# Later normalisation of output tiles, five row buffers, a split last projection, and rotation and gate products on GpSimd

### What does this kernel compute?

```python
def attn(x):                       # x: (8, 4096, 1024), 16 heads of 64
    Q, K, V = x @ Wq + bq, x @ Wk + bk, x @ Wv + bv
    Q, K = rope_pair(Q, K)         # even*cos - odd*sin, even*sin - odd*cos over all 1024 columns
    attn = softmax(causal(Q K^T) / 8)
    return (attn @ V) @ Wo + bo
x = layernorm(x + attn(x))
# the ffn takes a (2048, 1024) batch of rows with 8 experts, top 2, clipped gate and up:
#   glu = gate * sigmoid(1.702 * gate); inter = (up + 1) * glu; down projection, weighted sum
x = layernorm(x + ffn(x))
```

### What does the change do?

Four things change. The statistics, scale and final pass of an output tile move from 1, 2 and 3 slots behind its matmuls to 4, 6 and 8 (only the tiles O of chunks 3 and 35 keep the short lags), and the residual rows have five buffers in place of three: two lie in ACC, which is free when the expert rows have been stored. The last chunk's O is split: units P do 7 of the 8 contraction steps within block 35 and are added into the residual rows, and O of chunk 35 does the last one from CT on chip. The rotation (from the sixth on) and the gate products run on GpSimd, with two buffers EO; the expert bias, one run of 32 operations before, is spread over slots. The row maxima MX become bf16.

```diff
             if m >= 25:
-                longs += even([Unit("O", s - 1, qt) for qt in range(4)], 0.2, 1.0)
+                longs += even([Unit("O", s - 1, qt) for qt in range(4)], *((0.2, 1.0) if m < 31 else (0.05, 0.45)))
+            if m == 31:
+                longs += even([Unit("P", s, qt) for qt in range(4)], 0.68, 0.98)
...
-        for _ in range(8):
+        for _ in range(6):
             self.slots.append((None, []))
         for qt in range(4):
-            alone([Unit("O", 35, qt)])
-            for _ in range(3):
-                self.slots.append((None, []))
+            self.slots.append((None, [(Unit("O", 35, qt), 0, 1)]))
+            self.slots.append((None, []))
...
+def xi(o):
+    return o % 3 if o < 2 else (o - 2) % 5
...
-    EO = sb("EO", [128, 1024], BF16)
+    EOS = [sb(f"EO{i}", [128, 1024], BF16) for i in range(2)]
...
-    MX = sb("MX", [128, 3 * 128], F32)
+    MX = sb("MX", [128, 3 * 128], BF16)
...
+    XR = [XN[i][:, :] for i in range(3)] + [ACC[:, 1024 * i:1024 * (i + 1)] for i in range(2)]
...
+                elif x.kind == "O" and x.a == 35:
+                    if k == 7:
+                        i = e.matmul(aux[:, 512 * half:512 * (half + 1)], CT[(4 * 35 + 3) // 2 % 2][:, 128 * x.b:128 * (x.b + 1)],
+                                     WO[:, k, 512 * half:512 * (half + 1)], start=True, stop=True)
+                elif x.kind == "P":
+                    i = e.matmul(aux[:, 512 * half:512 * (half + 1)],
+                                 HB[:, 512 * k + 128 * x.b:512 * k + 128 * (x.b + 1)],
+                                 WO[:, k, 512 * half:512 * (half + 1)], start=(k == 0), stop=(k == 6))
...
+    def lag_o(x):
+        return (1, 2, 3, 4) if x.a in (3, 35) else (4, 6, 8, 9)
...
         if x.kind == "O":
-            dev_at.setdefault(x.slot + 1, []).append(x)
-            scale_at.setdefault(x.slot + 2, []).append(x)
-            out_at.setdefault(x.slot + 3, []).append(x)
+            dev_at.setdefault(x.slot + lag_o(x)[0], []).append(x)
+            scale_at.setdefault(x.slot + lag_o(x)[1], []).append(x)
+            out_at.setdefault(x.slot + lag_o(x)[2], []).append(x)
...
-        e.wait_ge(s_gu, 3 * x.i + 2)
-        e.tensor_scalar(U1, U1, -7.0, None, ALU.max).then_inc(s_gu, 1)
-
-    def dve_glu_tail(e, x):
+
+    def pool_glu(e, x):
+        e.wait_ge(s_gu, 2 * x.i + 2)
+        e.tensor_scalar(U1, U1, -7.0, 1.0, ALU.max, ALU.add).then_inc(s_up, 1)
         e.wait_ge(s_sg, 2 * x.i + 2)
         e.tensor_tensor(GL, SG[:, :], G1, ALU.mult).then_inc(s_gl, 1)
...
-        e.scalar_tensor_tensor(INTT[:, 256 * x.b:256 * (x.b + 1)], U1, 1.0, GL,
-                               ALU.add, ALU.mult).then_inc(s_int, 1)
+        e.wait_ge(s_up, x.i + 1)
+        e.tensor_tensor(INTT[:, 256 * x.b:256 * (x.b + 1)], U1, GL, ALU.mult).then_inc(s_int, 1)
...
+    def dve_part(e, x):
+        o = od.find[("O", 35, x.b, 0, 0)].i
+        e.wait_ge(s_u, x.u + 1)
+        e.wait_ge(s_xb, o + 1)
+        e.tensor_tensor(XR[xi(o)], AUX[x.bank][:, :], XR[xi(o)], ALU.add).then_inc(s_pa, 1)
...
             for x in rope_at.get(k, ()):          # VectorE's walk
-                dve_rope(e, x)
+                if x.rope < 5:
+                    rotate(e, x)
...
-            if x.rope > 0:
-                e.wait_ge(s_rope, 3 * x.rope - 1)
+            if x.rope > 1:
+                e.wait_ge(s_rope, 3 * x.rope - 4)
...
-        return x.slot - 12 if x.i < 5 else max(x.slot - 12, outs[x.i - 3].slot + 5)
+        y = rows_slot(x)
+        return y - 12 if x.i < 7 else max(y - 12, outs[x.i - 5].slot + lag_o(outs[x.i - 5])[3] + 1)
...
-        todo.setdefault(side + 6, []).append(("h1", 0))
+        for i in range(2 * NE):
+            todo.setdefault(side + 8 + 4 * i, []).append(("dnb", i))
...
+            for x in rope_at.get(k, ()):          # GpSimd's walk
+                if x.rope >= 5:
+                    rotate(e, x)
+            for x in tail_at.get(k, ()):
+                pool_glu(e, x)
...
+                elif x.b == 0 and x.a < 35:
+                    at(od.begin[x.a + 1] + 6, "cx", x)
                 elif x.b == 0:
-                    at(od.begin[x.a + 1] + 6, "cx", x)
+                    at(od.begin[35] + 64 + 12, "cx", x)
```

More of the change, by code:

```diff
@@ L30 @@
 class Unit:
-    PARTS = {"K": 2, "Q": 2, "Q2": 1, "V": 1, "B": 2, "O": 2, "G": 1, "D": 1, "T": 1, "S1": 1, "M": 1}
+    PARTS = {"K": 2, "Q": 2, "Q2": 1, "V": 1, "B": 2, "O": 2, "P": 2, "G": 1, "D": 1, "T": 1, "S1": 1, "M": 1}
     def __init__(self, kind, a=0, b=0, c=0, d=0):
@@ L301, in build_program @@
     TAB = [sb(f"TAB{i}", [128, 1536], BF16) for i in range(2)]
-    TABQ = sb("TABQ", [128, 768], BF16)
     P = [sb(f"P{i}", [128, 512], BF16) for i in range(3)]
-    EO = sb("EO", [128, 1024], BF16)
+    EOS = [sb(f"EO{i}", [128, 1024], BF16) for i in range(2)]
     T = sb("T", [128, 1024], BF16)
@@ L335, in build_program @@
     H1 = HB[:, 2048:4096]
+    TABQ = HB[:, 3072:3840]
     BVB, INTT, CXS = HB[:, 2048:3072], HB[:, 2048:4096], HB[:, 2048:4096]
@@ L370, in build_program @@
     s_cx = sem("cx_ld")
-    s_xn = [sem(f"xn{i}") for i in range(3)]
-    s_os = [sem(f"os{i}") for i in range(3)]
+    s_xn = [sem(f"xn{i}") for i in range(5)]
+    s_os = [sem(f"os{i}") for i in range(5)]
     s_fw = [sem(f"fw{i}") for i in range(4)]
@@ L383, in build_program @@
     s_zero, s_qz = sem("zero_strips"), sem("zero_rows_q")
+    s_pa = sem("part_added")
     s_oh, s_ln, s_lr = sem("resid"), sem("ln"), sem("ln_scale")
@@ L392, in build_program @@
     s_lse = sem("ln_sum")
-    s_lg = sem("ln_gate")
+    s_lg, s_up = sem("ln_gate"), sem("up_bounded")
     s_xb, s_dt, s_dm = sem("xbias"), sem("down_bias_part"), sem("down_bias")
@@ L420, in pe_bank @@
         elif y.kind == "G":
-            e.wait_ge(s_gu, 3 * y.i + 2)
+            e.wait_ge(s_gu, 2 * y.i + 2)
         elif y.kind == "D":
@@ L425, in pe_bank @@
             e.wait_ge(s_oh, y.i + 1)
+        elif y.kind == "P":
+            e.wait_ge(s_pa, y.i + 1)
         elif y.kind == "M":
@@ L492, in pe_waits @@
             e.wait_ge(s_wo, 16)
-        elif x.kind == "O":
+        elif x.kind == "O" and x.a == 35:
+            e.wait_ge(s_norm, 4 * 36)
+        elif x.kind in ("O", "P"):
             e.wait_ge(s_cx, 16 * (x.a - 28 + 2))
@@ L526, in pe_unit @@
             for k in range(8):
-                if (8 * half + k) * parts // 16 != part:
+                if (8 * half + k) * parts // 16 != part or (x.kind == "P" and k == 7):
                     continue
@@ L664, in dve_max, with rotate @@
             i.then_inc(s_m, 1)
-    def dve_rope(e, x):
+    def rotate(e, x):
         r = x.rope
@@ L687, in dve_rope @@
             e.wait_ge(s_rope, 3 * r)
-        even, odd = (EO[:, nq * i:nq * (i + 1)].unsqueeze(1).to_broadcast([128, 2, nq]) for i in range(2))
+        even, odd = (EOS[r % 2][:, nq * i:nq * (i + 1)].unsqueeze(1).to_broadcast([128, 2, nq]) for i in range(2))
         st2, t2 = (a[:, 0:2 * nq].rearrange("p (a c) -> p a c", a=2) for a in (st, T))
@@ L770, in dve_out @@
         o = x.i
-        xn = XN[o % 3]
+        xn = XR[xi(o)]
         e.wait_ge(s_u, x.u + 1)
-        e.wait_ge(s_xb, o + 1)
-        e.tensor_tensor(xn[:, :], AUX[x.bank][:, :], xn[:, :], ALU.add).then_inc(s_oh, 1)
+        if x.a == 35:
+            e.wait_ge(s_pa, x.b + 1)
+        else:
+            e.wait_ge(s_xb, o + 1)
+        e.tensor_tensor(xn, AUX[x.bank][:, :], xn, ALU.add).then_inc(s_oh, 1)
         e.wait_ge(s_oh, o + 1)
@@ L816, in vector_program @@
                 dve_copy(e, copy_at[k])
-            for x in tail_at.get(k, ()):
-                dve_glu_tail(e, x)
             for x in norm_at.get(k, ()):
@@ L829, in vector_program @@
                     dve_out(e, x)
+                elif x.kind == "P":
+                    dve_part(e, x)
                 elif x.kind == "B":
@@ L868, in act_unit @@
             e.wait_ge(s_u, x.u + 1)
-            if x.rope > 0:
-                e.wait_ge(s_rope, 3 * x.rope - 1)
+            if x.rope > 1:
+                e.wait_ge(s_rope, 3 * x.rope - 4)
             for half in range(2):
-                e.activation(EO[:, nq * half:nq * (half + 1)], aux[:, 512 * half:512 * half + nq], AF.Identity,
+                e.activation(EOS[x.rope % 2][:, nq * half:nq * (half + 1)], aux[:, 512 * half:512 * half + nq], AF.Identity,
                              bias=BKQ[:, col + half:col + half + 1]).then_inc(s_eo, 1)
@@ L938, in act_out @@
         else:
-            dst = XN[o % 3][:, :]
-        e.activation(dst, XN[o % 3][:, :], AF.Identity, bias=st[:, 15:16], scale=st[:, 14:15]).then_inc(s_on, 1)
+            dst = XR[xi(o)]
+        e.activation(dst, XR[xi(o)], AF.Identity, bias=st[:, 15:16], scale=st[:, 14:15]).then_inc(s_on, 1)
     def scalar_program(e):
@@ L964, in scalar_program @@
                 if part == 0:
-                    e.wait_ge(s_gu, 3 * x.i + 1)
+                    e.wait_ge(s_gu, 2 * x.i + 1)
                     if x.i > 0:
```

(63 more changed lines are left out.)

### What does the profiler show before the change?

The page is one execution under the profiler, slowest core; times in us unless marked ns, Lnnn a source line. Parts: engine busy times, 40 slices in busy tenths (PEclk is TensorE's granted clock), DMA queues, the critical chain, the costliest instruction groups (busy, mean ns, idle before and its releaser), DMA issues.

```text
span 3567.4 us, 62415 instructions; the slowest of 8 cores (3536.6 to 3567.4 us)
## 1 busy us (share of the span) xinstructions
PE 2697.4 (76%) x14400; PEld 1283.8 (36%) x14400; DVE 1964.2 (55%) x2429; ACT 1777.8 (50%) x3679; POOL 237.6 (7%) x209
## 2 busy tenths in 40 slices
PE   4257677785887877888888778888887777778885
PEld 2134344332343433433334333434343323333332
DVE  4223156564666645667666556566554666766722
ACT  1023322463555545655555556665565555555564
POOL 1000000072000000000000000000000011001001
PEclk8689899997999999999999999999998889989987
DMA  8655422323222223132222222222222121111112
GB/s 146 126 123 137 123 74 93 84 69 55 53 51 53 65 54 89 32 66 53 48 42 69 55 74 38 58 61 57 50 51 50 61 73 66 48 64 52 34 55 79
DMA packets 102555, 243.61 MB, mean 68 GB/s; under 512 B 13764, under 2 KB 63844, under 8 KB 95460
## 3 DMA queue, kind: packets, MB, share of 16 engines
q0 software_dynamic: 18864, 84.42, 14.7%
q1 hardware_dynamic: 83380, 155.19, 13.3%
HBM read 275.73 MB, written 48.38 MB: 91 GB/s over the span
## 4 chain that ended last, share of the span: by engine, by line
PE 56%; DVE 18%; issue 12%; ACT 5%; DMA 5%; POOL 2%; SPq 1%; DVEq 1%; ACTq 0%; POOLq 0%
PE CTX L599 11%; PE AUX L456 11%; PE S L580 10%; DVE MX L644 10%; PE AUX L533 8%; PE AUX L538 4%; PE AUX L551 3%; PE AUX L546 3%; ACT P L912 2%; PE AUX L557 2%; DVE CXB L703 2%; DMA KP<-ST 1%; ACT EO L872 1%; DMA q_d<-ST 1%; POOL XN L1093 1%
## 5 line engine op out<-in xcount | busy, mean ns | idle before, releaser
L644 DVE TENSOR_REDUCE MX<-AUX 128x2 f32<-128x1024 f32 (+3 forms) x1200 | 1338.1, 1137 | 712.6 <-PE AUX L456 524.7
L912 ACT ACTIVATE P<-S 128x512 bf16<-128x512 f32 (+9 forms) x2560 | 1259.2, 534 | 693.7 <-PE S L580 373.5
L599 PE MATMUL CTX<-P,VP 128*128 128x512 bf16 (+9 forms) x2560 | 918.6, 361 | 337.9 <-ACT P L912 174.7
L456 PE MATMUL AUX<-KP,QP 128*128 128x512 bf16 (+3 forms) x2400 | 727.9, 378 | 368.2 <-DVE MX L644 137.4
L580 PE MATMUL S<-QP,KP 128*128 128x512 bf16 (+9 forms) x2560 | 916.8, 362 | 3.7 <-issue 0.6
L599 PEld LDWEIGHTS CTX<-P,VP 128*128 128x128 bf16 x2560 | 254.2, 99 | 697.4 <-issue 519.2
L456 PEld LDWEIGHTS AUX<-KP,QP 128*128 128x128 bf16 x2400 | 190.1, 99 | 751.2 <-issue 706.8
L580 PEld LDWEIGHTS S<-QP,KP 128*128 128x128 bf16 x2560 | 253.7, 99 | 286.2 <-issue 70.0
L533 PE MATMUL AUX<-XT,WK 128*128 128x512 bf16 x768 | 198.9, 408 | 41.3 <-DMA XT<-x0T 37.2
L872 ACT ACTIVATE EO<-AUX,BKQ 128x512 bf16<-128x512 f32 (+1 forms) x168 | 104.7, 674 | 237.2 <-PE AUX L533 231.9
L538 PE MATMUL AUX<-WV,XT 128*128 128x256 bf16 x1536 | 193.2, 281 | 15.8 <-DVE MX L644 7.0
(11 more groups left out here) (93 smaller groups left out, 1778.8 us busy)
## 6 DMA issues: line engine op xcount, KB each, us to landing
XT<-xbf_d SPq DMA_DIRECT2D x44, 1024.0 KB, 5.3
FW<-gu POOLq DMA_DIRECT2D x64, 512.0 KB, 5.2
TAB<-tab SPq DMA_DIRECT2D x48, 384.0 KB, 6.2
FW<-dn POOLq DMA_DIRECT2D x32, 512.0 KB, 5.2
XN<-x SPq DMA_DIRECT2D x32, 512.0 KB, 4.4
out<-XN SPq DMA_DIRECT2D x32, 512.0 KB, 2.9
KP<-ST SPq DMA_DIRECT2D x192, 64.0 KB, 2.0
QP<-q_d SPq DMA_DIRECT2D x32, 260.0 KB
```

Of the source, the lines that this page charges most:

```text
L456: i = e.matmul(aux[:, 512 * hh:512 * hh + cols], qp[:, qbuf(s), h, 128 * qt:128 * (qt + 1)], kp[:, n % NSLOT, h, 0:cols], start=True, stop ...
L599: e.matmul(CTX[:, c0:nq], vp[:, n % NSLOT, kt % 4, VO[h]:VO[h] + 128], P[t % 3][:, c0:nq], start=first, stop=last).then_inc(s_pv, 1)
L644: e.tensor_reduce(mx[:, m, 2 * p:2 * p + 2, qt, c], aux[:, :].rearrange("p (b n) -> p b n", b=2)[:, :, 0:cols], axis=AX.X, op=ALU.max).the ...
L912: e.activation(P[t % 3][:, c0:nq], S2[t % 3][:, c0:nq], AF.Exp, scale=0.125).then_inc(s_exp, 1)
```

### How fast was the old version?

| what | before |
|---|---|
| time, median of three runs (lowest to highest) | 3629.66 us (3573.87 to 3736.3) |
| the profiled execution's own time, and its span | 3568.95 us, 3567.4 us |
| TensorE busy | 2697.4 us (76%) |
| VectorE busy | 1964.2 us (55%) |
| ScalarE busy | 1777.8 us (50%) |
| GpSimd busy | 237.6 us (7%) |
| TensorE busy in 900 to 2850 us / 2850 to 3525 us / the last 42 us | 1576.2 / 531.8 / 15.5 us |

### What did the forecast say?

TensorE was taken to set the pace, busy 2697 of 3567 us, idling mostly for VectorE or ScalarE. Terms of 45, 25, 40 and 20 us sum to 130, two thirds taken: 3485 us, 8 in 10 between 3400 and 3580.

### Faster or slower?

The edit saved 3.1% of the run time.

The changed kernel takes 3465.65 us (median of four runs, 3457.27 to 3643.55); the kernel before took 3601.76 us beside it (3571.54 to 3736.3). The ratio, which leaves out runs in which one die's clock was held down, is 0.9693, with a 95% interval of 0.9648 to 0.9737: about 110 us, or 3.1%, less.

The account below looks back on a forecast made before the run.

Parts of the forecast that it names:

- later normalisation of the output tiles: Output stage: normalising four to nine slots later has statistics ready when ScalarE asks for them; 40 us.
- The middle: Middle of the kernel: moving 79 rotations and the gate products to GpSimd shrinks TensorE's waits for VectorE; 45 us.
- Rotated tiles are mostly wanted a block later: Rotations on GpSimd: about 7 us each, but results are mostly needed only a block later; no separate loss counted.
- The expert bias: First gate weights: spreading the expert bias ends TensorE's 27.8 us wait for them; 25 us counted.
- the mechanism the prediction named for a slower kernel: GpSimd, some 700 us busier, returns gate products and rotations late, so VectorE and TensorE wait; about 3660 us.
- The end: Last 42 us: no context through memory, most of 15 us of matmuls moved earlier, no buffer wait; 20 us.
- The sum: Whole kernel: the terms for middle, expert bias, output stage and end add to 130 us; two thirds taken.
- The one-third discount: Whole kernel: only two thirds of the 130 us taken, since a removed wait often uncovers the next one.

### Why was the prediction right, and where its terms were off?

The main cause of the 110 us is the later normalisation of the output tiles, which is about half of the gain. With the short lags put back alone into the changed kernel, the ratio to the kernel before rises from 0.9693 to 0.9853 (1.6% of about 3570 us, 57 us; 51 us in the profiled runs), and the kernel before with the lags alone takes 0.9846 of its time. In blocks 28 to 34, where the output tiles are made, ScalarE waits 113.3 us for their statistics with the short lags and 6.0 with the long ones. All exponentials stand behind this wait on the same in-order engine, and TensorE waits 43.8 us for them instead of 5.6. The prediction counted 40 us for it, by the same mechanism; the blocks lost 43.

Point by point:

- **The middle, 45 us forecast, 58 measured** (blocks 6 to 27, 1827.7 to 1769.9). By the prediction, VectorE's copies and maxima come sooner once its rotations and gate products run on GpSimd. That mechanism was right: TensorE's waits for the context copy and the row maxima fell from 188 to 133 us there. The mis-sized step is that both moves were counted together by VectorE's load. The 79 rotations that moved, some 160 us of VectorE's work in the whole kernel, were worth 33 us here, and the gate products, about 70 us, were worth 29, each by putting it back alone. Together that is all of the 58, so nothing is left for the second EO buffer by itself or the bf16 row maxima, whose mean time did not fall (1137 ns before, 1142 after). On VectorE the gate products also idled 28 us behind ScalarE and behind each other (17.0 and 10.8), which a sum of durations leaves out.
- **"Rotated tiles are mostly wanted a block later": this step failed at the start.** A rotation takes 6.3 us on GpSimd, near the 7 forecast, but the Q2 tiles of the expert rows' attention are wanted at once. The start up to block 4 grew by 21 us, which was not in the sum. With the first 20 rotations on VectorE again, 16.6 us came back, 12.3 of them in the block in which TensorE had waited 9.87 us for the rotated queries. Of these about 9 are the later end of the rotation; the rest fits weight loads that left beside the queries' stores, which no run separates. The other 4 of the 21 us are within what the cores of one run differ by. What the rotation on GpSimd gained in the middle it mostly lost before block 6: put back on VectorE, the profiled kernel was only 11 us slower.
- **The expert bias, 25 us forecast.** Alone it is worth 26 us (298.7 to 272.6 in blocks 4 and 5). In the changed kernel 18 are left: VectorE stands 15.56 us behind a gate product that follows the bias on GpSimd, and TensorE 14.27 us behind VectorE. With the rotations put back on VectorE this wait is at most 3.2 us on any core, and the two blocks take 270.9 us instead of 280.3. This is the mechanism the prediction named for a slower kernel; it struck once, not 64 times.
- **The end, 20 us forecast, 7 measured.** After the last exponential the kernel takes 25.8 us instead of 45.4, as forecast. But the matmuls that moved into block 35 were treated as free, and the block takes 123.5 us instead of 110.9. This is work more than clock: TensorE's granted clock in the block was 0.80 to 0.94 over the eight cores, against 0.85 before, and at 0.94 it still took 119.7 us, with TensorE busy for 96.4, where the kernel with the lags alone took 101.3 at 0.95, busy for 82.2. That kernel, without the split projection, takes 101.3 and 46.3 us for the two stretches, 147.6 together; the changed one takes 149.3. The split therefore shows no gain beyond what the lags give. No run undid it alone, so that the rest of the change hides a cost there stays possible.
- **The sum.** The terms, 130 us, were right in direction; the stretches that gained brought 139 us and those that lost took 34. The one-third discount, taken because a removed wait often uncovers the next one, left 87 us, and the measured gain is about 110. It stood in for losses at the start and in block 35 that should have been terms of their own, so that the total came as near as it did is in part luck.

The clock is part of the output stage's gain, but not of the middle's, where it was 0.97 before and after. About half of what the long lags bring in blocks 28 to 34 is not idle time removed but matmuls at the higher level: the same matmuls took 481.0 us at a granted clock of 0.90 and 457.3 at 0.95.

### What carries over to other kernels?

Where an in-order engine serves a hot loop and a slow chain, put each step of the chain far enough behind its input that the engine never waits for it; here that was half of the gain and cost no buffer. Work moved to a slower engine has to be costed by who wants its result next and by what already stands in that engine's queue, tile by tile: tiles wanted a block later gained, the few wanted at once lost. Work shifted from the tail into a busy block is not free, so count both stretches.

### What was unexpected of the hardware?

- The granted clock moved with TensorE's short idle gaps. In blocks 28 to 34 it was 0.90 when TensorE waited 43.8 us, in 28 pieces of up to 4.7 us, for late exponentials, and 0.95 when it waited 5.6.
- VectorE's context multiplication, which reads two SBUF tiles, slowed from 661 to 797 ns (144 of them, 20 us) when GpSimd became busy. In the instruction records of core 4 of the changed kernel the 28 that overlapped a GpSimd operation took 1.32 us on average and the other 116 took 0.67. The row maxima, which read one PSUM tile, stayed at 1137 and 1142 ns. The Trainium skill's page "SBUF — State Buffer" (SBUF: two separate sides) says that a GpSimd operation that reads SBUF and a VectorE operation with two SBUF inputs share a port pair that is held for a whole instruction; the trace agrees, with 1.32 against 0.67 us.
- On GpSimd the one-input operation of the gate products took longer than the two-input ones of the same 256 columns, 1066 ns against 673 and 676; on VectorE it took 231.
